# A strided attention-convolution: one-output products first, two moves of v behind the exp, and y's low part ahead of the slab work

**Profile.** The page is one execution under the profiler, slowest core; times in us unless marked ns, Lnnn a source line. Parts: engine busy times, 40 slices in busy tenths (PEclk is TensorE's granted clock), DMA queues, the critical chain, the costliest instruction groups (busy, mean ns, idle before and its releaser), DMA issues.

```text
span 4910.4 us, 154696 instructions
## 1 busy us (share of the span) xinstructions
PE 4148.9 (84%) x59924; PEld 3627.1 (74%) x59924; DVE 2996.4 (61%) x5456; ACT 1951.9 (40%) x3849; POOL 3408.3 (69%) x2322
## 2 busy tenths in 40 slices
PE   0002999999999999999999999999999999999998
PEld 0002888888887888888888888788888888888887
DVE  8997555555555655555555556555655555656554
ACT  0001444444444444444444444444444444444443
POOL 0002777777777777777777777777777777777775
PEclk9999999999999999999999999999999999999999
DMA  9784888887787888888888888888887788888885
GB/s 373 312 366 163 232 233 237 238 236 232 233 233 231 235 234 232 241 231 236 237 236 240 233 240 237 231 232 233 240 240 232 237 237 239 235 233 241 234 236 171
DMA packets 1000864, 1180.74 MB, mean 240 GB/s; under 512 B 416580, under 2 KB 863944, under 8 KB 995784
## 3 DMA queue, kind: packets, MB, share of 16 engines
q1 hardware_dynamic: 715400, 607.59, 41.2%
q0 software_dynamic: 110656, 402.70, 24.1%
q10 hardware_dynamic: 174080, 160.50, 13.8%
HBM read 627.02 MB, written 220.18 MB: 173 GB/s over the span
## 4 chain that ended last, share of the span: by engine, by line
POOL 41%; DMA 31%; issue 18%; DVE 4%; PE 3%; POOLq 1%; ACTq 1%; ACT 1%; DVEq 0%; SPq 0%
DMA out_y<-res 27%; POOL yl L388 11%; POOL xraw L378 10%; POOL xl L383 7%; POOL slab L399 6%; DMA agvg<-in_x 4%; POOL sums L402 4%; POOL res L414 2%; PE psv L485 1%; DVE slab L683 1%; DVE res L683 1%; ACTq L251 1%; PE psp L538 1%; POOLq L227 1%; POOL slab L394 1%
## 5 line engine op out<-in xcount | busy, mean ns | idle before, releaser
L485 PE MATMUL psv<-wvh,xl 128*128 128x256 f32 (+1 forms) x3072 | 1071.9, 349 | 130.3 <-ACT vtok L618 130.3
L528 PE MATMUL psc<-agvg 126*32 126x78 f32 x40960 | 1108.4, 252 | 29.4 <-issue 6.9
L528 PEld LDWEIGHTS psc<-agvg 126*32 126x32 f32 x40960 | 986.9, 112 | 182.7 <-issue 100.3
L485 PE MATMUL psv<-wvl,xh 128*128 128x256 f32 (+1 forms) x3072 | 1043.0, 340 | 0.0
L485 PE MATMUL psv<-wvh,xh 128*128 128x256 f32 (+1 forms) x3072 | 1040.0, 339 | 0.0
L646 ACT ACTIVATE yh<-y 128x1024 fp32r<-128x1024 f32 x256 | 273.1, 1067 | 1427.1 <-issue 1198.3
L767 DVE TENSOR_TENSOR y<-psc,y 128x156 f32<-128x156 f32 x1016 | 298.6, 294 | 797.3 <-PE psc L528 786.9
L485 PEld LDWEIGHTS psv<-wvh,xl 128*128 128x128 f32 x3072 | 580.5, 189 | 231.1 <-ACT vtok L618 182.8
L538 PE MATMUL psp<-wph,yl 128*128 128x256 f32 x2052 | 628.6, 306 | 142.2 <-POOL yl L388 136.2
L622 ACT ACTIVATE vtok<-psv,vscale 128x256 f32<-128x256 f32 x768 | 364.4, 474 | 912.9 <-PE psv L485 906.8
L414 POOL DMA_DIRECT2D res<-in_x x254 | 183.6, 723 | 750.4 <-DMA out_y<-res 720.2
(11 more groups left out here) (81 smaller groups left out, 7143.9 us busy)
## 6 DMA issues: line engine op xcount, KB each, us to landing
agvg<-in_x SPq DMA_DIRECT2D x32, 4096.0 KB, 12.1
slab<-in_x POOLq DMA_DIRECT2D x256, 512.0 KB, 6.1
xraw<-in_x SPq DMA_DIRECT2D x512, 256.0 KB, 4.4
res<-in_x POOLq DMA_DIRECT2D x254, 512.0 KB
out_y<-res POOLq DMA_DIRECT2D x254, 512.0 KB, 5.4
agvg<-vtok ACTq DMA_DIRECT2D x1024, 126.0 KB
agvg<-vtok SPq DMA_DIRECT2D x1024, 126.0 KB
scr_probs<-tl SPq DMA_DIRECT2D x256, 324.0 KB
```

The costliest lines, as they stand in the source:

```text
L485: last = nc.tensor.matmul(psv[:, bank, at * C:(at + n) * C], x_part[:, k, 2 * a + row, first:first + P], w_part[:, a, ki, kj].rearrange("p ...
L528: last = nc.tensor.matmul(psc[part, s % 2, n // 4, 3 * GR * (g - g0):3 * GR * (g - g0 + 1)], vg[0:KP, k, g, n * HD:(n + 1) * HD], probs[:, n],
```

**Timings so far.**

| | value |
|---|---|
| median of 3 runs | 4922.3 us (4918.07 to 4926.19) |
| profiled execution | 4911.98 us |
| its span | 4910.4 us |
| PE busy | 4148.9 us (84%) |
| POOL busy | 3408.3 us (69%) |
| DVE busy | 2996.4 us (61%) |
| ACT busy | 1951.9 us (40%) |
| chain that ended last | POOL 41%, DMA 31%, issue 18% |

**Task.**

```python
pooled = xb.reshape(B, C, h, s, w, s).mean(axis=(3, 5))
a = pooled_tokens @ attn_w.T + attn_b
a = softmax(a.reshape(B, h*w, heads, 9, 9).transpose(0, 2, 1, 3, 4) * scale, axis=-1)
v = einsum('blpi,poi->blpo', unfolded_x, Wp)         # 9 positions p
o = einsum('bnlpq,bnlqd->bnlpd', a, v_by_head)
y = fold(o, (H, W)) @ proj_w.T + proj_b
return x + y                                          # a is made of _gn(x)
```

**Patch.** Three edits. The first group of products of a column has one output (the third row of weights) and the second has two, where it was the other way round; the counts of moves that later groups wait for follow (`EV`). ScalarE issues three of its five moves of v where it issued all, and the other two behind the exp of the same step. GpSimd does the sum and the load of the slab at the end of its step, behind y's low part, the store and the bias.

```diff
-EV = (2, 3, 5, 7, 9)
+EV = (1, 3, 5, 7, 9)
@@ GpSimd, step(t)
                 if present(t + 4):
                     less_mean(t + 4)
-                if present(t + 5):
-                    sum_slab(t + 5)
-                if present(t + 6):
-                    load_slab(t + 6)
                 if present(t + -1):
                     wait(pool, s_ra, lin(t, 2))
                 if present(t):
                     y_lo(t)
                 if present(t + -1):
                     store_res(t + -1)
                 if present(t):
                     bias_res(t)
+                if present(t + 5):
+                    sum_slab(t + 5)
+                if present(t + 6):
+                    load_slab(t + 6)
@@ TensorE, v_group(t, i)
                 if i == 0:
+                    last = product(t, bank, 0, 0, 2, 1)
+                elif i == 1:
                     product(t, bank, 0, 0, 0, 1)
                     last = product(t, bank, 1, 0, 1, 1)
-                elif i == 1:
-                    last = product(t, bank, 0, 0, 2, 1)
@@ ScalarE, v_out(t, i)
                 if i < 2:
-                    for n in range(2 - i):
-                        ki = 2 * i + n
+                    for n in range(1 + i):
+                        ki = 2 - 2 * i + n
@@ ScalarE, step(t)
                 if present(t + 1):
-                    move_v(act, t + 1, NG // 2, NG)
+                    move_v(act, t + 1, NG // 2, NG // 2 + 3)
...
                 if present(t + 3):
                     exp(t + 3)
+                if present(t + 1):
+                    move_v(act, t + 1, NG // 2 + 3, NG)
                 if ahead:
                     v_out(t + 2, 2)
```

**Outcome.** New time over old: 0.996, so close to no change.

| | before | after |
|---|---|---|
| median | 4921.02 us (5 runs) | 4894.4 us (5 runs, 4891.83 to 4902.35) |
| profiled execution, its span | 4911.98, 4910.4 us | 4893.25, 4891.7 us |
| mean granted TensorE clock | 0.996 | 0.981 |

The account below looks back on a forecast made before the run. The prediction took GpSimd's order of work, with its wait for the landed store of `res`, to set the end. Its sum was 4922 - 252 + 100, near 4770 us, with a range of 4670 to 4930 us.

Parts of the forecast that it names:

- GpSimd's loop: GpSimd's order of work sets the end; its 712.5 us wait for the landed store of `res` delays TensorE by 128.8 us.
- The two waits of TensorE: TensorE waits 128.8 us for y's low part and 122.8 us for two moves of psv; both go, 251.6 us together.
- hold up the fifth group hardly: Two moves behind the exp delay the third group's eviction to near 2508.3; the fifth group would start near 2508.6 anyway.
- stall the first combination: The two late moves must land before the next combination, with some 2.7 us left: about 0.4 us a step, some 100 us.
- The rival named for the other side: Late moves need over 4 us to land, stalling the first combination 1.4 us a step, 358 us; near 5030 us; slower 0.21.

**Why the prediction was right in its direction and wrong in its size.**

- GpSimd's loop (store, its landing, the next load) closes the step, and moving the slab work out of it ends that: right. Its wait for the landed store fell from 712.5 to 4.8 us, and its work left the chain of waits. In the kernel before, the slab's load issued later by itself gave 4743.2 us, a gain of 179 us.
- The two waits of TensorE were priced at 252 us, from the rows of its matmuls. They were worth more: the first three groups of products and the projection behind them took 6.49 us a step before and 4.95 us after, 1.54 us or 390 us in all. The rows of the weight loads, which stand first at a wait, had said so, 389 us together in the kernel before (500 to 4800 us):

```profile
PEld psp L538 <- POOL yl L388: 215.4, 220, 3.5
...
PEld psv L485 <- ACT vtok L618: 173.8, 249, 2.4
```

- The late moves would hold up the fifth group hardly: right. They would stall the first combination by 0.4 us a step, some 100 us: the wait ahead of it measures 0.37 us a step more than before, about 95 us. Luck has a share in that, as the landing time of some 3.1 us that the estimate implies was read from no row; the last move landed 3.7 us after its issue of 0.83 us began, in the mean.
- The step that failed is the price of that wait, 100 us in the sum, which was taken for its own length alone. The combination itself grew from 4.36 to 5.08 us and what follows it, up to the logits, from 3.51 to 3.81 us, 1.02 us or about 260 us over 256 steps; 0.64 us of the 1.02 is TensorE standing idle inside the combination. So 390 us were won and some 370 us lost (260, 95, and 17 ahead of the fifth group), and the time moved by 27 us (4921.0 to 4894.4 us). That it still moved the way forecast is luck in part: two terms were far too small, and what is left between them is small.
- The rival named for the other side, a stall of 1.4 us a step for 358 us, had nearly this loss, but not its way: the moves did not land that late, and the wait grew by 0.37 us alone.

The main cause of the small gain is the two moves behind the exp. With all five moves issued ahead again and the rest of the change kept, the kernel took 4748.5 us, 146 us less, with a combination of 4.37 us. With the two moves left out (two groups of v never moved) it took 4536.5 us, 385 us less than before the change, close to the 390 us won. A wait is enough to bring the loss back, without the moves' traffic: with a short wait on ScalarE put ahead of each combination of that last kernel, 0.65 us of waiting a step brought it to 5170.6 us and the combination to 5.60 us.

The way in which a wait grows is told by the trace. The combination runs through 320 matmuls and weight loads in 4.3 us, and its idle stretches recur at the end of a block of 256 instructions, and end 1.2 to 1.6 us after a packet of instructions has landed. The table has the means over the steps in which a block ends behind the eightieth product (some 130 in each kernel): the wait of TensorE's matmuls ahead of the combination, the share of GpSimd's queue (its loads and stores) in the DMA engines' time in the combination's first two us, when the last packet of instructions ahead of the block's end started, against the start of the combination (median), and the idle inside the combination, the wait for VectorE left out.

| kernel | wait, us | GpSimd's share | packet, us | idle, us |
|---|---|---|---|---|
| before | 0.00 | 0.03 | -1.6 | 0.00 |
| changed, all five moves ahead again | 0.00 | 0.04 | -1.4 | 0.00 |
| changed, two moves left out | 0.02 | 0.12 | -1.2 | 0.05 |
| before, slab's load put beside res's | 0.00 | 0.70 | -1.8 | 0.35 |
| changed, both loads issued later | 1.40 | 0.00 | 1.2 | 0.52 |
| changed | 0.34 | 0.30 | 1.6 | 1.12 |
| changed, slab's load issued later | 0.36 | 0.47 | 3.0 | 1.54 |
| two moves left out, a wait put in | 0.65 | 0.44 | 3.1 | 1.75 |

Without a wait the packet mostly starts ahead of the combination, with one mostly behind its start. A wait without GpSimd's loads idles 0.52 us, those loads without a wait 0.35 us, and both together 1.12 us and more. So the wait brings the idle on and the loads at that time lengthen it; how much of the 1.12 us is which was not separated, as each edit of the changed kernel that moved the one moved the other too. An idle stretch such as the 3.3 us above was followed by a granted clock of 0.50 (0.981 in the mean, 0.996 before). That TensorE, held at the wait, cannot run ahead in its instructions and so asks for the next block too late is my reading of this; the late start of the packet fits it, but no run measured the asking itself.

My first theory after the result, that GpSimd's loads at the start of the combination alone delay the instructions, did not hold. Moving slab's load alone gave 5002.9 us, moving both loads 5040.1 us. Such loads have some effect: in the kernel before, slab's load put beside res's raised the combination to 4.62 us. Why the two kernels with later loads are slower than the changed one is explained only in part: with slab's load moved, res's load came earlier and GpSimd's share at the start of the combination grew (0.47 in place of 0.30); with both moved, the late moves landed later, 4.8 us after the issue of the last began in place of 3.7. What the change of product groups is worth apart from GpSimd's new order was not tried.

**What to carry to other kernels.**

A transfer that lands just in time is not free even where the wait itself is short: ahead of a dense run of small matmuls, price the wait together with the idle at the ends of instruction blocks behind it and the clock lost to it. When one edit takes a wait away and another adds one elsewhere, time each alone; here 390 us won and 370 us lost nearly cancelled. Read the weight loads' waits beside the matmuls', as the larger of them was the right price here.

**What the runs showed of the hardware.**

- TensorE's instructions come in packets of 16,384 bytes, 256 instructions each. The idle at their ends has no releaser in the profile ("issue"); that it recurs every 256 instructions gives it away.
- A wait of 0.65 us ahead of the combination cost 634 us over 256 steps, 2.5 us each, with GpSimd's queue at 0.44 of the DMA engines' time in the combination's first two us.
- A transfer of v of at most 126 KB landed 3.3 to 4.7 us after its issue began (5th to 95th percentile after the change).
- In the stretch behind 3.3 us of idle TensorE was granted 0.50 of its clock, the 1.2 GHz level.
